# Unread matmuls in TensorE's waits, and M's halves ahead of the context's, in a perceiver layer on one Trainium2 core

## The chip, the cores and the metric

One Trainium2 chip, one of its cores. Five engines take part: TensorE (PE; its weight loads are listed as PEld), VectorE (DVE), ScalarE (ACT), GpSimd (POOL) and SyncE (SP, which here only issues DMAs). Each engine works through its own list of instructions in order, and they meet at semaphores: an instruction can add to one when it is done, and an engine can be told to wait until one has reached a value. The metric is the device time of one execution in microseconds (us); lower is better. The inputs are one fixed draw, and the host only lays arrays out.

## The reference

Three residual layers on x, 2 sequences of 512 tokens of 512 numbers:

```python
# 1. cross-attention over a context of 8192 rows per sequence, one weight W for both sides
xn = layernorm(x)
ex, eo = xn @ W.T + b, ctx @ W.T + b
x = x + softmax(ex @ eo.T) @ ctx
# 2. retention, 16 heads of 32, with xpos rotation and a decay mask, group norm and a gate
r = groupnorm((rotate(q) @ rotate(k).T * decay) @ v)        # q, k, v = layernorm(x) @ Wq, Wk, Wv + biases
x = x + (silu(layernorm(x) @ Wg + bg) * r) @ Wo + bo
# 3. mixture of 8 experts, 2 per token, 256 places per expert
xn = layernorm(x)
top2 = top_k(softmax(xn @ gate_w.T), 2)                     # places given out in token order; later ones drop
x = x + sum_over_2(gate * fc2(relu(fc1(xn) + b1)) + b2)
```

## The kernel before

Precision comes from splitting: a float32 operand becomes a rounded float16 "high" half, made by ACT as a scaled copy, and a float16 "low" half, the rest, which DVE makes right after by a subtraction. A product of two split operands is three matmuls (`three`, lines 72 to 74: high by high, high by low, low by high) that add up in one PSUM bank. There are eight banks, `bank[0]` to `bank[7]`, of 512 float32 columns. Every engine's list is written out by hand, and the order of the calls in `sync`, `gpsimd`, `scalar`, `vector` and `tensor` is the order of execution.

**First part, function `attention`.** The scores need only M, the product of W's transpose with W: (xn M) ctx' plus terms with the bias. So at the start PE forms M from W alone, in four row blocks e, each with four column blocks d: the high products of block 0 as soon as the first high half is there (line 1423), its mixed products (lines 1427 and 1429), then `three` for blocks 1 and 2. Ahead of block 3 it transposes the four normalized token tiles of sequence 0 (`norm_turn`, line 209: four transposes a tile, three banks, so the fourth tile waits for the low half of the first). After block 3 come 48 matmuls of one column for `u` (W's transpose times b). ACT makes M's high halves (line 764, semaphore `m_hi`), DVE its low ones (line 954, `m_lo`). Then PE forms Q = xn M for sequence 0 (48 matmuls of 512 columns, with the transposes of sequence 1's tiles in between; these wait for DVE's layer norm of sequence 1, whose statistics are line 165 and whose application is line 200), and for sequence 1 as soon as all its tiles are split. ACT turns each Q block into float32 (line 628) and a high half (line 631).

The context comes in 32 chunks of 512 rows, in a transposed form `ctx_t` and a natural one `ctx_n`, four pieces of 256 KB each, loaded by POOL's queue. `t_high` on ACT (line 599) and `t_low` on DVE (line 921) split the pieces of `ctx_t`; a piece's buffer is loaded again when its halves are made. Chunk 0 is split in the start, after the token tiles and before M's halves, on both engines; everything later on those two engines (the conversion of `u`, the layer norm of sequence 1, Q) stands behind it.

The main loop has 128 units (32 chunks by 4 token tiles) of 24 matmuls of 512 columns: scores three units ahead, then the softmax on DVE and ACT, a turn of the probabilities by DMA, and the product with `ctx_n`. From unit 73 the retention of sequence 0 is spread over the units.

Behind the loop stands the **drain**: retention of sequence 1, its gates, the output projection `out(4)` to `out(7)` (12 matmuls of 512 columns each, which need the gated values' low halves, line 1216), the layer norm for the experts with its transposes (`moe_turns`, line 209) and the router's logits (12 matmuls of 8 columns a tile; the last tile's in float32, line 1744). `head_means` (line 1620) sits between the first transposes.

**Second part, function `experts`**, behind a barrier of all engines. DVE finds each token's two experts (lines 2053 to 2065); PE counts places: one matmul with `ones` and `base` (line 2187), then, when DVE has set `chosen`, sixteen more (lines 2189 and 2192); DVE turns the counts into places and into one-hot rows `picked`; PE gathers expert 0's tokens with 64 matmuls of 256 columns (line 2201), ACT and DVE copy them out (lines 2016 and 2174), and the loop over 8 experts by 4 chunks of fc1 and fc2 begins. While it does this DVE also splits the first weight pieces (`lows`, line 2048), nine of them between the routing and the copies.

Of the kernel before, what the change touches and what calls it, by code (L numbers as in the profile page):

```python
# [15 lines left out]
F16 = mybir.dt.float16  # L16
# [6 lines left out]
P = 128  # L23
# [5 lines left out]
KD = D // P  # L29
# [40 lines left out]
def three(pe, out, left_hi, left_lo, right_hi, right_lo, first, last):  # L70

    pe.matmul(out, left_hi, right_hi, start=first, stop=False)  # L72
    pe.matmul(out, left_hi, right_lo, start=False, stop=False)  # L73
    return pe.matmul(out, left_lo, right_hi, start=False, stop=last)  # L74


def perceiver_layer(nc, t):
# [79 lines left out]
def wait(engine, sem, value):  # L157

    if not isinstance(value, int) or value > 0:
        engine.wait_ge(sem, value)  # L160
# [43 lines left out]
def norm_turn(pe, s, m, sem, i, n):  # L204

    pe.wait_ge(sem["xn"], n + 1)
    wait(pe, sem["xt_lo"], n - len(m) + 1)
    for k in range(KD):
        last = pe.transpose(m[n % len(m)][:, k, :], s["XN"][:, i, k * P:(k + 1) * P], s["ident"][:, :])
    last.then_inc(sem["xt_psum"], 1)  # L210
# [13 lines left out]
def batch_tiles(b):  # L224
    return range(b * SEQ_TILES, (b + 1) * SEQ_TILES)


def semaphores(nc, prefix, names):
    return {n: nc.alloc_semaphore(prefix + n) for n in names}
# [5 lines left out]
def attention(nc, t, s, arena):  # L235
# [59 lines left out]
    all_ones = arena.take([P])  # L295
# [45 lines left out]
    bank = s["banks"]  # L341
# [99 lines left out]
    sem = semaphores(nc, "a_", names)  # L441
# [151 lines left out]
    def scalar(act):  # L593
        def t_high(parity, k, count, chunk):

            act.wait_ge(sem[f"ct_in{k}"], 16 * (chunk + 1))
            if k == 0:
                wait(act, sem["score"], count - KD)
            act.activation(t_hi[:, parity * KD + k, :], ctx_t[:, k, :], ACT.Copy)\  # L599
               .then_inc(sem["ct_hi"], 1)  # L600
# [157 lines left out]
        for i in batch_tiles(0):  # L758
            norm_high(act, s, LN_BANKS, sem, i, i)
        for k in range(KD):  # L760
            t_high(0, k, k, 0)
        for k in range(KD):
            act.wait_ge(sem["m_psum"], k + 1)
            act.activation(w_hi[:, 3, k, :], bank[2 + k][:, :], ACT.Copy, scale=1 / W_SCALE)\
               .then_inc(sem["m_hi"], 1)
        act.wait_ge(sem["u_cols"], 1)
        act.activation(u_hi[:, :], u_cols[:, :], ACT.Copy).then_inc(sem["u_hi"], 1)
        norm_root(act, s, sem, batch_tiles(1), 1)
# [133 lines left out]
    def vector(dve):  # L902
# [15 lines left out]
        def t_low(parity, k, count, chunk):  # L918

            dve.wait_ge(sem["ct_hi"], count + 1)  # L920
            dve.tensor_tensor(t_lo[:, parity * KD + k, :], ctx_t[:, k, :],  # L921
                              t_hi[:, parity * KD + k, :], ALU.subtract).then_inc(sem["ct_lo"], 1)
# [25 lines left out]
        for i in batch_tiles(0):  # L948
            norm_low(dve, s, LN_BANKS, sem, i, i)
        for k in range(KD):  # L950
            t_low(0, k, k, 0)
        for k in range(KD):
            dve.wait_ge(sem["m_hi"], k + 1)
            dve.scalar_tensor_tensor(out=w_lo[:, 3, k, :], in0=bank[2 + k][:, :],
                                     scalar=1 / W_SCALE, in1=w_hi[:, 3, k, :],
                                     op0=ALU.mult, op1=ALU.subtract).then_inc(sem["m_lo"], 1)
# [5 lines left out]
        dve.tensor_copy(norm_b[:, 0:1], SMALL[:, 32:33]).then_inc(sem["norm_b"], 1)  # L962
        dve.wait_ge(sem["u_hi"], 1)
        dve.tensor_tensor(u_lo[:, :], u_cols[:, :], u_hi[:, :], ALU.subtract).then_inc(sem["u_lo"], 1)
        dve.wait_ge(sem[f"x_in{LT}"], 16)
        for i in batch_tiles(1):
            norm_stats(dve, s, sem, i)
# [450 lines left out]
            dve.tensor_tensor(row_lo[:, i, :], XN[:, i, :], row_hi[:, i, :], ALU.subtract)  # L1418

    def tensor(pe):  # L1420
        pe.wait_ge(sem["wx_hi"], 1)
        for d in range(KD):
            pe.matmul(bank[2 + d][:, :], w_hi[:, 4, 0, d * P:(d + 1) * P], w_hi[:, 4, 0, :],
                      start=True, stop=False)
        pe.wait_ge(sem["wx_lo"], 1)
        for d in range(KD):
            pe.matmul(bank[2 + d][:, :], w_hi[:, 4, 0, d * P:(d + 1) * P], w_lo[:, 4, 0, :],
                      start=False, stop=False)
            pe.matmul(bank[2 + d][:, :], w_lo[:, 4, 0, d * P:(d + 1) * P], w_hi[:, 4, 0, :],
                      start=False, stop=False)  # L1430
        for e in range(1, KD):
            if e == KD - 1:
                pe.wait_ge(sem["ident_in"], 16)
                for i in batch_tiles(0):
                    norm_turn(pe, s, LN_BANKS, sem, i, i)
            pe.wait_ge(sem["wx_lo"], e + 1)
            for d in range(KD):
                last = three(pe, bank[2 + d][:, :], w_hi[:, 4, e, d * P:(d + 1) * P],
                             w_lo[:, 4, e, d * P:(d + 1) * P], w_hi[:, 4, e, :],
                             w_lo[:, 4, e, :], False, e == KD - 1)  # L1440
                if e == KD - 1:
                    last.then_inc(sem["m_psum"], 1)
# [4 lines left out]
        for d in range(KD):  # L1447
            for e in range(KD):
                last = three(pe, SMALL[:, 16 + d:17 + d], w_hi[:, 4, e, d * P:(d + 1) * P],
                             w_lo[:, 4, e, d * P:(d + 1) * P], xb_hi[:, e:e + 1],  # L1450
                             xb_lo[:, e:e + 1], e == 0, e == KD - 1)
# [161 lines left out]
        def head_means(b):  # L1613
            if b == 0:
                pe.wait_ge(sem["head_in"], 64)
                pe.wait_ge(sem["gate"], 1)
            else:
                pe.wait_ge(sem["masked"], GH * TILES)
            pe.wait_ge(sem["sums"], b + 1)
            pe.matmul(bank[HEAD_BANK[b]][:, 0:2 * GROUPS], same_head, sums.rearrange("p a g -> p (a g)"),  # L1620
                      start=True, stop=True).then_inc(sem["head_psum"], 1)

        def out(i):
            b, c = i // QT, i % QT
            if b == 0:
                pe.wait_ge(sem["gate"], QT)
                pe.wait_ge(sem["means"], 1)
            else:
                pe.wait_ge(sem["gate"], TILES)
                pe.wait_ge(sem["ret"], TILES)  # L1630
            for g in range(GROUPS):
                if c == 0:
                    pe.wait_ge(sem["g_lo"], b * GROUPS + g + 1)
                last = three(pe, bank[OUT_BANK[i]][:, :], gated_hi[b][:, g, c * P:(c + 1) * P],
                             gated_lo[b][:, g, c * P:(c + 1) * P], w_hi[:, 4, g, :], w_lo[:, 4, g, :],
                             g == 0, g == GROUPS - 1)
            last.then_inc(sem["wo"], 1)
# [52 lines left out]
        def moe_turns(b, *tiles):  # L1690

            for i in tiles:
                norm_turn(pe, s, MOE_BANKS[b], moe, i, i)

        def logits(*tiles):

            for i in tiles:
                pe.wait_ge(moe["xt_lo"], i + 1)
                for k in range(KD):
                    three(pe, bank[LOGIT_BANK][:, i * EXPERTS:(i + 1) * EXPERTS],  # L1700
                          xt_hi[:, k, i * P:(i + 1) * P], xt_lo[:, k, i * P:(i + 1) * P],
                          s["gw_hi"][:, k, :], s["gw_lo"][:, k, :], k == 0, k == KD - 1)
# [23 lines left out]
        pe.wait_ge(sem["masked"], GH * TILES)  # L1726
        moe_turns(0, 0, 1)
        head_means(1)
        moe_turns(0, 2, 3)
        out(4)  # L1730
        out(5)
        pe.wait_ge(sem["gw_lo"], 1)
# [4 lines left out]
        pe.wait_ge(sem["means"], BATCH)  # L1737
        moe_turns(1, 4, 5, 6)
        logits(4)
        moe_turns(1, 7)  # L1740
        logits(5, 6)
        pe.wait_ge(moe["xt_hi"], TILES)
        for k in range(KD):
            pe.matmul(bank[LOGIT_BANK][:, (TILES - 1) * EXPERTS:TILES * EXPERTS], last_turned[:, k, :],
                      s["gw_s"][:, k, :], start=(k == 0), stop=(k == KD - 1))
    return sem, dict(sync=sync, gpsimd=gpsimd, scalar=scalar, vector=vector, tensor=tensor)


# [41 lines left out]
def experts(nc, t, s, arena):  # L1790
# [12 lines left out]
    ones = few.take([P], F16)  # L1803
# [28 lines left out]
    bank = s["banks"]  # L1832
# [33 lines left out]
    sem = semaphores(nc, "e_", names)  # L1866
# [316 lines left out]

    def tensor(pe):

        pe.wait_ge(sem["ones"], 1)
        pe.matmul(bank[2][:, 0:PICKS * EXPERTS], ones, base, start=True, stop=False)
        pe.wait_ge(sem["chosen"], 1)
        pe.matmul(bank[2][:, 0:PICKS * EXPERTS], before, chosen.rearrange("p n e -> p (n e)"),
                  start=False, stop=False)  # L2190
        for n in range(PICKS - 1):
            last = pe.matmul(bank[2][:, (n + 1) * EXPERTS:PICKS * EXPERTS], ones,
                             chosen[:, n:n + 1, :].to_broadcast([P, PICKS - 1 - n, EXPERTS]),
                             start=False, stop=(n == PICKS - 2))
# [89 lines left out]
        back(TILES - 1, 1)  # L2284

    return dict(sync=sync, gpsimd=gpsimd, scalar=scalar, vector=vector, tensor=tensor)


# [82 lines left out]
```

## Time and profile before

| | |
|---|---|
| time, median of 3 runs | 1253.68 us (1253.35 to 1255.87) |
| profiled execution, its own time | 1253.44 us |
| its span in the trace | 1251.7 us |
| PE busy | 1214.1 us, 97%, 7455 matmuls |
| DVE, ACT, POOL busy | 944.9, 672.7, 227.1 us |
| granted TensorE clock, mean | 0.99 of full speed |

How to read it: the span is that of the traced instructions; 1.74 us of the execution's time lie outside of it. A busy share is an average over very different stages, and matmuls are pipelined, so that a busy PE need not be at its peak. The granted clock is either at full speed (1.00, 2.4 GHz) or at half (0.50, 1.2 GHz); a mean between the two is a stretch with a change in it. In the strip of 40 slices it is below 0.9 in two neighbouring slices alone, 845 to 908 us.

### The profile page before, as it was taken

What the parts mean: (1) busy time and instruction counts of PE and PEld (TensorE: products, weight loads), DVE (VectorE), ACT (ScalarE), POOL (GpSimd) and SP (SyncE); (2) the same over time, 40 slices, a digit from 0 to 9 for tenths busy, and PEclk for the clock granted to TensorE, in tenths of its full rate; (3) what the DMA queues carried; (4) which work ended last, traced back from release to release, by engine and by line L of the source; (5) the groups of instructions that cost most, each with busy time, mean ns of one, the idle gap of its engine ahead of it and who ended that gap; (6) DMA issues with size and microseconds to landing.
All of it is one profiled execution on the core that took longest, in us unless ns stands there. A gap on an engine that the chain in (4) does not pass through costs nothing. (4 is left out here: it accounts for less than half of the span.)

```text
span 1251.7 us, 21203 instructions
## 1 busy us (share of the span) xinstructions
PE 1214.1 (97%) x7455; PEld 646.0 (52%) x7455; DVE 944.9 (75%) x2015; ACT 672.7 (54%) x1409; POOL 227.1 (18%) x357
## 2 busy tenths in 40 slices
PE   8999999999999999999999999987799999999998
PEld 4444444444444444444444434443567666666664
DVE  7588777777778878888987677997776656665667
ACT  5555555554444635454535463335467666666662
POOL 2222222222222112121222110111250000000023
PEclk9999999999999999999999999998799999999999
DMA  7277777977877647473645533212287577657764
GB/s 267 82 177 187 181 179 185 214 176 187 202 169 153 151 108 179 101 183 94 171 118 144 113 98 76 74 64 82 85 289 247 206 252 245 232 203 253 246 215 136
DMA packets 197081, 210.38 MB, mean 168 GB/s; under 512 B 159447, under 2 KB 159959, under 8 KB 188416
## 3 DMA queue, kind: packets, MB, share of 16 engines
q1 hardware_dynamic: 169568, 120.28, 36.2%
q0 software_dynamic: 26848, 87.91, 24.0%
q8 instruction: 50, 0.82, 0.3%
q10 hardware_dynamic: 576, 1.05, 0.2%
q14 instruction: 39, 0.32, 0.1%
HBM read 159.05 MB, written 14.16 MB: 138 GB/s over the span
## 5 line engine op out<-in xcount | busy, mean ns | idle before, releaser
L72 PE MATMUL bank<-arena_sb 128*128 128x512 f16 (+2 forms) x1840 | 634.8, 346 | 6.8 <-DVE arena_sb L921 3.1
L73 PE MATMUL bank<-arena_sb 128*128 128x512 f16 (+2 forms) x1840 | 634.5, 345 | 0.0
L74 PE MATMUL bank<-arena_sb 128*128 128x512 f16 (+2 forms) x1840 | 634.3, 345 | 0.0
L72 PEld LDWEIGHTS bank<-arena_sb 128*128 128x128 f16 x1840 | 180.0, 98 | 167.8 <-DVE arena_sb L921 4.6
L74 PEld LDWEIGHTS bank<-arena_sb 128*128 128x128 f16 x1840 | 180.0, 98 | 156.8
L73 PEld LDWEIGHTS bank<-arena_sb 128*128 128x128 f16 x1840 | 180.0, 98 | 155.1
L828 ACT ACTIVATE arena_sb<-arena_sb 128x1 f32<-128x1 f32 x128 | 26.0, 203 | 348.3 <-DVE arena_sb L1336 348.3
L2048 DVE SCALAR_TENSOR_TENSOR arena_sb<-arena_sb 128x512 f16<-128x512 f32 x256 | 158.1, 686 | 15.0 <-ACT arena_sb L1962 11.1
L507 POOL DMA_DIRECT2D arena_sb<-ctx_t x128 | 69.0, 539 | 540.4 <-DVE arena_sb L921 516.9
L1301 DVE SCALAR_TENSOR_TENSOR XN_sb<-XN_sb,arena_sb,bank 128x512 f32<-128x512 f32 x128 | 95.3, 745 | 69.7 <-PE bank L74 69.3
L2142 DVE TENSOR_TENSOR arena_sb<-arena_sb 128x1024 f16<-128x1024 f32 x32 | 39.2, 1225 | 89.9 <-ACT arena_sb L1991 89.9
L1328 DVE TENSOR_REDUCE arena_sb<-bank 128x1 f32<-128x512 f32 x128 | 87.8, 686 | 23.8 <-PE bank L74 23.7
L1313 DVE SCALAR_TENSOR_TENSOR arena_sb<-arena_sb 128x512 f16<-128x512 f32 x128 | 88.0, 687 | 18.7 <-ACT arena_sb L837 18.3
L921 DVE TENSOR_TENSOR arena_sb<-arena_sb 128x512 f16<-128x512 f32 x128 | 87.6, 686 | 16.2 <-ACT arena_sb L599 16.0
L927 DVE TENSOR_TENSOR arena_sb<-arena_sb 128x512 f16<-128x512 f32 x128 | 87.4, 685 | 1.1 <-ACT arena_sb L607 1.1
L831 ACT ACTIVATE arena_sb<-bank,arena_sb 128x512 f32<-128x512 f32 x128 | 85.7, 669 | 0.0
L1981 ACT ACTIVATE arena_sb<-bank,arena_sb 128x256 f32<-128x256 f32 x128 | 53.1, 470 | 59.9 <-PE bank L74 59.9
L1970 ACT ACTIVATE arena_sb<-arena_sb 128x512 f16<-128x512 f32 x128 | 69.9, 617 | 26.5 <-PE bank L74 26.5
L837 ACT ACTIVATE arena_sb<-arena_sb 128x512 f16<-128x512 f32 x128 | 80.6, 630 | 4.0
L599 ACT ACTIVATE arena_sb<-arena_sb 128x512 f16<-128x512 f32 x128 | 78.4, 615 | 0.0
L607 ACT ACTIVATE arena_sb<-arena_sb 128x512 f16<-128x512 f32 x128 | 78.4, 615 | 0.0
L1962 ACT ACTIVATE arena_sb<-arena_sb 128x512 f16<-128x512 f32 x128 | 69.6, 615 | 16.1 <-DMA arena_sb<-fc 16.1
(244 smaller groups left out, 1198.0 us busy)
## 6 DMA issues: line engine op xcount, KB each, us to landing
arena_sb<-fc SPq DMA_DIRECT2D x64, 1024.0 KB, 5.1
arena_sb<-ctx_t POOLq DMA_DIRECT2D x128, 256.0 KB, 4.3
arena_sb<-ctx_n POOLq DMA_DIRECT2D x128, 256.0 KB, 4.3
disp<-arena_sb SPq DMA_DIRECT2D x16, 256.0 KB, 4.9
expert_out<-arena_sb SPq DMA_DIRECT2D x7, 512.0 KB, 3.3
arena_sb<-w POOLq DMA_DIRECT2D x12, 256.0 KB, 4.9
arena_sb<-w POOLq DMA_DIRECT2D x2, 1024.0 KB, 10.4
arena_sb<-arena_sb SPq DMA_TRANSPOSE x128, 3.1
```

The costliest lines, as they stand in the source:

```text
L72: pe.matmul(out, left_hi, right_hi, start=first, stop=False)
L73: pe.matmul(out, left_hi, right_lo, start=False, stop=False)
L74: return pe.matmul(out, left_lo, right_hi, start=False, stop=last)
L599: act.activation(t_hi[:, parity * KD + k, :], ctx_t[:, k, :], ACT.Copy)\
L831: act.activation(prob[:, m, :], bank[m][:, :], ACT.Exp, bias=nbias[:, q:q + 1], accum_out=rows[:, q:q + 1]).then_inc(sem["prob"], 1)
L837: act.activation(weighed[:, m, 0:CHUNK], prob[:, m, :], ACT.Copy, scale=P_SCALE).then_inc(sem["p_hi"], 1)
L921: dve.tensor_tensor(t_lo[:, parity * KD + k, :], ctx_t[:, k, :], t_hi[:, parity * KD + k, :], ALU.subtract).then_inc(sem["ct_lo"], 1)
L927: dve.tensor_tensor(n_lo[:, parity * KD + k, :], ctx_n[:, k, :], n_hi[:, parity * KD + k, :], ALU.subtract).then_inc(sem["cn_lo"], 1)
L1301: dve.scalar_tensor_tensor(out=acc[:, here, :], in0=acc[:, here, :], scalar=alpha[:, q:q + 1], in1=bank[4 + m][:, :], op0=ALU.mult, op1=AL ...
L1313: dve.scalar_tensor_tensor(out=weighed[:, m, CHUNK:2 * CHUNK], in0=prob[:, m, :], scalar=P_SCALE, in1=weighed[:, m, 0:CHUNK], op0=ALU.mult ...
L1328: dve.reduce_max(cmax[:, q:q + 1], bank[m][:, :], AX).then_inc(sem["cmax"], 1)
L2048: dve.scalar_tensor_tensor(out=lo[:, par * KD + k, :], in0=raw[:, par, k, :], scalar=W_SCALE, in1=hi[:, par * KD + k, :], op0=ALU.mult, op ...
```

## The change

A helper `keep_warm` issues matmuls of a 128x128 float16 view of a constant with itself, into a bank that holds nothing at that time; nothing reads the result. It is called at five places in the first part (28 matmuls at the start, as soon as the constant of ones is set; 36 behind `head_means(1)`; 46 ahead of `out(4)`; 36 behind `logits(4)`) and at two in the second (40 at its begin, 12 behind the wait for `ones`): 198 matmuls. And ACT and DVE split M ahead of chunk 0 of the context; on DVE the context's low halves come after `u`'s as well.

```diff
+def keep_warm(pe, out, fp32, count):
+    data = fp32.bitcast(F16)
+    for _ in range(count):
+        pe.matmul(out, data[:, 0:P], data[:, 0:P], start=True, stop=True)
...
@@ scalar(act), first part
         for i in batch_tiles(0):
             norm_high(act, s, LN_BANKS, sem, i, i)
         for k in range(KD):
-            t_high(0, k, k, 0)
-        for k in range(KD):
             act.wait_ge(sem["m_psum"], k + 1)
             act.activation(w_hi[:, 3, k, :], bank[2 + k][:, :], ACT.Copy, scale=1 / W_SCALE)\
                .then_inc(sem["m_hi"], 1)
+        for k in range(KD):
+            t_high(0, k, k, 0)
         act.wait_ge(sem["u_cols"], 1)
         act.activation(u_hi[:, :], u_cols[:, :], ACT.Copy).then_inc(sem["u_hi"], 1)
@@ vector(dve), first part
         for i in batch_tiles(0):
             norm_low(dve, s, LN_BANKS, sem, i, i)
         for k in range(KD):
-            t_low(0, k, k, 0)
-        for k in range(KD):
             dve.wait_ge(sem["m_hi"], k + 1)
...
         dve.wait_ge(sem["u_hi"], 1)
         dve.tensor_tensor(u_lo[:, :], u_cols[:, :], u_hi[:, :], ALU.subtract).then_inc(sem["u_lo"], 1)
+        for k in range(KD):
+            t_low(0, k, k, 0)
         dve.wait_ge(sem[f"x_in{LT}"], 16)
@@ tensor(pe), first part
+        pe.wait_ge(sem["ones"], 1)
+        keep_warm(pe, bank[7][:, 0:P], all_ones, 28)
         pe.wait_ge(sem["wx_hi"], 1)
...
         moe_turns(0, 0, 1)
         head_means(1)
+        keep_warm(pe, bank[5][:, 0:P], s["ident"][:, :], 36)
         moe_turns(0, 2, 3)
+        keep_warm(pe, bank[5][:, 0:P], s["ident"][:, :], 46)
         out(4)
...
         logits(4)
+        keep_warm(pe, bank[2][:, 0:P], s["ident"][:, :], 36)
         moe_turns(1, 7)
@@ tensor(pe), second part
+        keep_warm(pe, bank[5][:, 0:P], s["ident"][:, :], 40)
         pe.wait_ge(sem["ones"], 1)
+        keep_warm(pe, bank[5][:, 0:P], s["ident"][:, :], 12)
         pe.matmul(bank[2][:, 0:PICKS * EXPERTS], ones, base, start=True, stop=False)
```

## Rows read from the trace of the kernel before

**Rows 1.** Busy time by stretch: PE, PEld, DVE, ACT, POOL, then PE's clock, DMA

```profile
100.00:150.00 50.00, 50.00 (x233) 22.67 (x232) 40.62 (x93) 27.26 (x64) 13.36 (x25) 1.00 0.73 180
950.00:1000.00 50.00, 50.00 (x354) 34.63 (x353) 31.73 (x47) 33.97 (x65) 0.00 (x0) 1.00 0.67 230
861.30:864.60 3.30, 0.20 (x2) 0.00 (x0) 2.20 (x5) 2.98 (x5) 0.00 (x0) 0.52 0.00 0
879.50:881.90 2.40, 0.46 (x12) 0.36 (x12) 2.30 (x6) 0.92 (x4) 0.00 (x0) 1.00 0.00 0
881.90:886.70 4.80, 3.61 (x36) 3.36 (x36) 2.79 (x6) 3.09 (x6) 0.00 (x0) 0.50 0.00 0
898.90:903.70 4.80, 4.80 (x45) 4.08 (x44) 3.63 (x8) 0.81 (x4) 3.89 (x4) 0.99 0.93 319
```

**Rows 2.** Timeline of PE in the first loads: start, length, line, operands, idle before

```profile
4.66 1.89 PE L1423 MATMUL bank<-w_hi_sb 128*128 128x512 f16 x4 [4.66 <-ACT w_hi_sb L751]
...
8.04 0.41 PE L1427 MATMUL bank<-w_lo_sb,w_hi_sb 128*128 128x512 f16 x1
...
14.11 1.47 PE L209 MATMUL bank<-ident_sb,XN_sb 128*128 128x128 f32 x12
16.22 0.63 PE L209 MATMUL bank<-ident_sb,XN_sb 128*128 128x128 f32 x4 [0.63 <-DVE xt_lo_sb L220]
...
21.36 0.38 PE L72 MATMUL bank<-xt_hi_sb,w_hi_sb 128*128 128x512 f16 x1 [0.61 <-DVE w_lo_sb L954]
...
35.03 0.39 PE L72 MATMUL bank<-xt_hi_sb,w_hi_sb 128*128 128x512 f16 x1 [0.23 <-DVE xt_lo_sb L220]
```

**Rows 3.** Timeline of POOL, DVE and ACT in the first loads

```profile
0.76 0.20 POOL L499 MEMSET arena_sb<- 128x128 f32 x1 [0.29 <-POOLq L2363]
...
7.09 1.36 DVE L932 SCALAR_TENSOR_TENSOR w_lo_sb<-arena_sb,w_hi_sb 128x512 f16<-128x512 f32 x2 [1.10 <-ACT w_hi_sb L751]
...
11.93 1.92 DVE L200 TENSOR_SCALAR XN_sb<-X_sb,mv_sb,rstd_sb 128x512 f32<-128x512 f32 x4
...
17.37 2.18 ACT L599 ACTIVATE arena_sb<-arena_sb 128x512 f16<-128x512 f32 x4
...
19.45 2.04 ACT L764 ACTIVATE w_hi_sb<-bank 128x512 f16<-128x512 f32 x4
...
23.42 2.47 DVE L165 BATCH_NORM_STATS2 stats_sb<-X_sb 128x6 f32<-128x512 f32 x4
...
26.51 0.67 ACT L628 ACTIVATE arena_sb<-bank,arena_sb 128x512 f32<-128x512 f32 x1
```

**Rows 4.** Timeline of PE in the drain

```profile
860.27 1.23 PE L209 MATMUL bank<-ident_sb,XN_sb 128*128 128x128 f32 x8 [2.60 <-DVE xt_lo_sb L220]
864.63 0.59 PE L72 MATMUL bank<-w_hi_sb,arena_sb 128*128 128x512 f16 x1 [3.13 <-DVE arena_sb L1216]
...
868.36 0.38 PE L72 MATMUL bank<-w_hi_sb,arena_sb 128*128 128x512 f16 x1
...
877.98 1.47 PE L209 MATMUL bank<-ident_sb,XN_sb 128*128 128x128 f32 x12
...
882.97 1.11 PE L209 MATMUL bank<-ident_sb,XN_sb 128*128 128x128 f32 x4 [2.52 <-DVE XN_sb L200]
...
884.77 1.88 PE L1744 MATMUL bank<-gw_s_sb,arena_sb 128*128 128x8 f32 x8
```

**Rows 5.** Timeline of DVE in the drain

```profile
866.40 1.47 DVE L1216 TENSOR_TENSOR arena_sb<-XN_sb,arena_sb 128x512 f16<-128x512 f32 x2
```

**Rows 6.** Timeline of DVE and PE at the routing

```profile
888.43 0.23 DVE L2053 TENSOR_REDUCE arena_sb<-bank 128x8 f32<-128x64 f32 x1 [3.71 <-PEq L132]
...
891.76 0.29 PE L2189 MATMUL bank<-arena_sb 128*128 128x128 f16 x1 [2.81 <-DVE arena_sb L2065]
...
894.10 9.52 PE L2201 MATMUL bank<-arena_sb,w_hi_sb 128*128 128x256 f16 x64 [1.23 <-DVE arena_sb L2076]
...
896.33 5.50 DVE L2048 SCALAR_TENSOR_TENSOR arena_sb<-arena_sb 128x512 f16<-128x512 f32 x9
```

## The prediction

> **What bounds the kernel now.** I read the page's busy shares first (PE 97%), then busy time and granted clock by stretch, then the timelines of PE, DVE and ACT around PE's waits. The two big loops leave PE no idle time and full speed: 50.00 of 50.00 us in both, clock 1.00 [rows 1]. So time won ahead of a loop moves the whole loop forward, and what can be won lies in three short stages: the first loads, the drain, the routing. In each the reader is to see two things: PE waits, and its clock falls to half behind a stretch without dense matmuls.
>
> At the start PE's first matmul is at 4.66, and eight matmuls of 512 columns lie between that and 8.04, 0.42 apart; from there 28 lie before 14.11, 0.217 apart [rows 2]. The first spacing is half speed, the second full. In the drain PE waits 2.60 and 3.13 us; the clock reads 0.52 from 861.3, and the first group of `out(4)` goes slowly [rows 1, 4]. Later PE has 0.46 us of work in 2.40, and then the clock is 0.50 up to 886.7 and on into the gather [rows 1]; the gather's 64 matmuls take 9.52 [rows 6], where the last 45 matmuls of that stretch take 4.80, 0.107 each [rows 1].
>
> The base is the profiled execution, 1253.44 us, whose span is 1251.7; the median of the runs is 0.24 above it. I subtract from 1253.44.
>
> **Price of a filler.** No row shows dense float16 matmuls of 128 columns. The spacing goes with the columns, 0.217 at 512 and 0.107 at 256 [rows 1, 2], which makes 0.054 at full speed and 0.107 at half. The nearest row with 128 columns is float32 transposes, 12 in 1.47 [rows 2], 0.11 each; that is the upper end. I take 0.054, as the fillers have the type of the first two.
>
> **Fill at the start, 28.** The ones are set at 0.96 [rows 3]. At half speed 28 take 3.0 us and end at about 4.0, 0.6 ahead of the first W half: cost nothing. The wait for W covers it; were it gone, 3.0 us would stand on the path. If the clock is up by 4.7, M's first three blocks save 8 x 0.207 = 1.65 and end at 12.45 instead of 14.11. W's third low half (7.09 + 0.68 = 7.8) is early enough, and token tile 0 is normalized at 12.4 [rows 3]. But DVE is with the other tiles until 13.85 (11.93 + 1.92) and some small operations more, so tile 0's low half ends at about 14.85, and the fourth tile's transposes, which wait for it, start at 14.9 instead of 16.22. M's last block (12 x 0.217) is done at about 18.0 instead of 19.3: 1.3 won.
>
> **M ahead of the context.** Now Q's start, 21.36, waits 0.61 for M's first low half [rows 2], which stands behind four context halves on ACT (2.18) and DVE. After the change ACT rounds each block as it comes (0.51 each [rows 3]); the last is high at 18.7 and low at 19.4 (a low half is 0.61, nine in 5.50 [rows 6]). PE is through with `u` at 20.75 - 1.3 = 19.4, so Q starts there, 1.95 early. What is late next: ACT does the context's high halves from 18.7 to 20.9, and `u`'s high half stands behind them. DVE idles from about 19.8 to 21.1, then `u`'s low half, then the four context lows (2.45), and the statistics of sequence 1 start at 23.65 instead of 23.42 [rows 3], 0.23 late. Behind them come the norm, ACT's three Q conversions (from 26.51 + 0.23, 1.24 a pair, so to 30.5), the high half of tile 5 and its low half at 31.9; PE's last transposes stand at 31.9 instead of behind Q's fourth block at 33.0; with 0.6 for each of transposes, high and low half, sequence 1's Q starts at 33.8 instead of 35.03 [rows 2]. So of 1.95 won at Q's start 1.2 are left, and PE waits for layer norms meanwhile. Without an early clock the same chain starts 1.3 later: statistics at 25.0, Q of sequence 1 at 35.1, a loss of 0.1. The reorder alone is worth nothing. **Start term: -1.2, ends -1.3 and +0.1.**
>
> The reload of `ctx_t` for chunk 1, four DMAs of POOL's queue, waits for the context's low halves and goes some 3 us later; two weight loads, a memset of the accumulator and the reload of `ctx_n` are queued behind it. Chunk 1 is wanted in the main loop only, over 10 us (48 matmuls) behind 33.8, so nothing waits.
>
> **Drain, 36 and 46.** PE is free at 857.67; 36 x 0.054 = 1.95 end at 859.6, ahead of the transposes at 860.27. 46 x 0.054 = 2.5 lie in the 3.13 us ahead of 864.63 [rows 4]. Both are covered, and PE is dense, so I let the clock stay at full. `out(4)` then waits for its low halves: the last is ready at 866.40 + 1.47 = 867.87 [rows 5], so its last group starts at 867.9 instead of 868.36. **-0.45**, carried by dense `out` work to the next transposes. At half speed before, the gated halves set the pace anyway: that is why so little is won.
>
> **Drain, 36.** PE is free at 880.45, 2.52 ahead of 882.97; 1.95 fit. The four transposes then take 0.6, as the fourth tile at 16.22 did [rows 2], instead of 1.11, but ACT's copy of that tile stands behind a table load and gains 0.2; the eight float32 matmuls take 0.95 instead of 1.88 [rows 4]. **-1.15**; if the clock falls in the small work here, nothing. PE then ends at 885.05 instead of 886.65. DVE waited for PE's sequencer up to 888.43 [rows 6], so the barrier opens at 886.8.
>
> **Routing, 40 and 12.** PE waits for `chosen`, 891.76 before, 890.15 now; so there are 3.3 us for 52 fillers. At full speed they take 2.8: covered, end 889.65. At half speed 5.6, to 892.4, and everything behind `chosen` is late by up to 2.2. Which? Between the last filler at about 882.1 and 886.8 PE has only transposes, 24 logits matmuls of 8 columns, the float32 ones and the barrier. The nearest rows are those of 877.98 to 881.9, transposes and small logits too, behind which the clock fell [rows 1, 4]. So I take it that it has fallen by 886.8 and rises during the 52. The chain behind `chosen` is then 0.5 to 1.9 late, while the gather at full speed takes 64 x 0.107 = 6.85 instead of 9.52. What is late next is DVE: its nine lows, 5.50, end 7.7 behind the barrier's old course (901.83 [rows 6]) and now at 900.2 plus that delay, 900.7 to 902.1; the copies behind them began at about 903.0, just ahead of the gather's end at 903.62. Against 903.0 - 1.6 this is -0.7 to +0.7: **0 beside the shift of 1.6**. With the clock held the copies start at 900.2 (DVE), **-1.2**.
>
> Sum: -1.2 - 0.45 - 1.15 + 0 = -2.8: **1250.6**.
>
> **Against it, from the skill.** The Trainium skill, TensorE: Matmul & The Clock Gate, section "Back-to-back issue gap", puts a sustained stream of pairs of weight load and matmul at about 81 ns for 128 columns. By an estimate from that page the fillers would overrun three of their gaps.
>
> **Rivals.** (a) *The clock holds through logits and barrier.* For: PE's wait there is shorter than with no filler at all. Against: the falls of the clock above [rows 1]. -1.2 more: 1249.4. (b) *The start gives nothing*: the clock rises no sooner than before, because the fill stops 0.6 short of real work. For: the reorder alone gives nothing by the chain above. Against: dense work starts at 1 instead of 4.66. 1250.6 + 1.2 = 1251.8; with (a)'s routing 1250.6. (c) *Fillers 1.5 times as far apart*, 0.08 each, midway between the two ends: 46 end 0.7 behind 864.63, 36 end 0.45 late, 52 take 4.2 and end 0.9 late; 2.0 lost, 1252.6 with the forecast's other terms. This is the course that the Trainium skill's figure above would give. (d) *Slower*: fillers at the upper end, 0.107 to 0.11, because the clock is at half or the weight loads set the pace. 36 then end at 861.5 and push the transposes; 46 push `out(4)` by 2.9; 36 push the last transposes by 1.4; 52 push `chosen` by 2.3: +6.6, against -5.2 of clock (the above and the gather's 2.4): 1254.8. It decides from about 0.09 a filler. Against it: the clock is at full up to the wait that the first 36 fill, as it fell only at the end of the next transposes, 8 in 1.23 [rows 4].
>
> **How the numbers follow.** Forecast 0.36, (a) 0.25, (b) 0.27, (c) 0.07, (d) 0.05. A measurement of this kernel can tell about 0.2%, 2.5 us, from no change: below 1251.2 is faster. The forecast lies there mostly (0.27 of 0.36), (a) always, (b) with (a)'s routing (0.1): 0.62 faster. Slower is (d): 0.05. The rest, 0.33, is the same. Range: low from (a) with 0.6 of spread (a quarter of that between the three runs), 1248.8; high takes (b) and (c) and stops short of (d): 1253.2. All but (d) are faster or the same.
>
> **What would show it.** In the changed profile: matmuls 0.217 apart from 4.7 on; Q's first matmul near 19.4, with a wait for DVE's layer norm near 27; the second sequence's Q near 33.8; clock 1.00 from 858 to about 882; fillers 0.054 apart; the last group of `out(4)` right behind its low half; the barrier 1.6 earlier against `out(7)`'s old course; at the routing fillers 0.107 apart at first, and the copies ended by DVE's lows and not by the gather. Wrong would make it: half speed in the first fillers of the drain, a filler ending after what it waits for, or a wait of PE in the main loop that takes the start's gain back.

## The result and the profile after

The changed kernel takes 1252.56 us (median of 21 runs, 1250.94 to 1253.86) against 1254.22 for the kernel before (21 runs, 1253.07 to 1256.04): a ratio of 0.9985, 95% interval 0.9978 to 0.9992. It is faster by 0.15%, less than the 0.2% called faster in the prediction. Its profiled execution took 1250.94, the shortest of the 21, with a span of 1249.2 against 1251.7. So the trace shows the change at its best, 2.5 us; the median shows 1.7. Where that 0.8 and the rest of the forecast went is what the experiments had to find. (The fills of the first part stand at four places, not at five as the section on the change has it; 198 is their number.)

PE's timeline in the first loads of the changed kernel (start, length, engine, line, operation, operands, count, idle before):

```profile
1.02 3.17 PE L81 MATMUL bank<-arena_sb 128*128 128x128 f16 x28 [1.02 <-POOL arena_sb L506]
...
4.79 1.88 PE L1432 MATMUL bank<-w_hi_sb 128*128 128x512 f16 x4 [0.61 <-ACT w_hi_sb L758]
...
13.42 1.47 PE L216 MATMUL bank<-ident_sb,XN_sb 128*128 128x128 f32 x12
15.52 0.63 PE L216 MATMUL bank<-ident_sb,XN_sb 128*128 128x128 f32 x4 [0.63 <-DVE xt_lo_sb L227]
...
19.91 0.38 PE L72 MATMUL bank<-xt_hi_sb,w_hi_sb 128*128 128x512 f16 x1
...
34.48 0.39 PE L72 MATMUL bank<-xt_hi_sb,w_hi_sb 128*128 128x512 f16 x1 [0.24 <-DVE xt_lo_sb L227]
```

The 28 fillers take 3.17 us, 0.107 apart: half speed, ended at 4.19. The first four matmuls behind them still take 1.88, and only from 6.5 on are they 0.22 apart; before, that was from 8.04 on [rows 2]. The speed is read from the spacing here: the profile's clock column shows 1.00 from 1 to 13 us in every profile of this document, also where these matmuls are 0.42 apart. The token tiles' transposes in M ("M's transposes" below) come at 13.42 instead of 14.11, those of the fourth tile at 15.52 instead of 16.22, sequence 1's Q at 34.48 instead of 35.03 [rows 2]: 0.55 won.

PE's timeline from the last tile's turn of q to the last logits:

```profile
837.50 0.66 PE L1545 MATMUL bank<-ident_sb,arena_sb 128*128 128x128 f32 x4 [2.05 <-DVE arena_sb L1068]
...
851.15 0.22 PE L72 MATMUL bank<-arena_sb 128*128 128x128 f16 x1 [1.02 <-DVE arena_sb L1108]
...
856.97 2.17 PE L81 MATMUL bank<-ident_sb 128*128 128x128 f16 x36
859.71 1.23 PE L216 MATMUL bank<-ident_sb,XN_sb 128*128 128x128 f32 x8 [0.57 <-DVE xt_lo_sb L227]
...
860.77 2.73 PE L81 MATMUL bank<-ident_sb 128*128 128x128 f16 x46
...
867.37 0.39 PE L72 MATMUL bank<-w_hi_sb,arena_sb 128*128 128x512 f16 x1
...
879.33 2.17 PE L81 MATMUL bank<-ident_sb 128*128 128x128 f16 x36
...
881.99 0.66 PE L216 MATMUL bank<-ident_sb,XN_sb 128*128 128x128 f32 x4 [0.49 <-DVE XN_sb L207]
...
883.46 1.06 PE L1756 MATMUL bank<-gw_s_sb,arena_sb 128*128 128x8 f32 x8 [0.23 <-ACT arena_sb L906]
```

The first line is a wait of 2.05 us which the prediction passed over; more of it below. The fillers of the drain are 0.056 apart ((2.73 - 0.22) / 45), full speed. The last group of `out(4)` starts at 867.37 instead of 868.36, the four transposes take 0.66 instead of 1.11, the float32 logits 1.06 instead of 1.88 [rows 4].

PE and then DVE at the routing, DVE's copies in the kernel before, and the windows of the changed kernel around it (columns as in [rows 1]):

```profile
886.31 4.69 PE L81 MATMUL bank<-ident_sb 128*128 128x128 f16 x52 [1.79 <-PEq L139]
...
890.89 0.22 PE L2203 MATMUL bank<-arena_sb 128*128 128x128 f16 x1
...
892.86 7.16 PE L2215 MATMUL bank<-arena_sb,w_hi_sb 128*128 128x256 f16 x64 [1.24 <-DVE arena_sb L2088]
```

```profile
886.31 0.23 DVE L2065 TENSOR_REDUCE arena_sb<-bank 128x8 f32<-128x64 f32 x1 [2.57 <-PEq L139]
...
889.28 0.29 DVE L2077 TENSOR_TENSOR arena_sb<-arena_sb 128x128 f16<-128x128 f32 x1
...
895.09 5.50 DVE L2060 SCALAR_TENSOR_TENSOR arena_sb<-arena_sb 128x512 f16<-128x512 f32 x9
900.50 1.42 DVE L2186 CAST arena_sb<-bank 128x256 f16<-128x256 f32 x4
```

```profile
903.00 1.42 DVE L2174 CAST arena_sb<-bank 128x256 f16<-128x256 f32 x4 [1.17 <-PE bank L2201]
```

```profile
884.00:886.00 2.00, 0.52 (x5) 0.43 (x4) 0.00 (x0) 0.00 (x0) 0.00 (x0) 1.00 0.00 0
886.00:888.00 2.00, 1.69 (x24) 1.72 (x25) 1.66 (x14) 1.17 (x3) 0.20 (x1) 0.79 0.02 4
888.00:890.00 2.00, 2.00 (x22) 2.00 (x20) 1.93 (x18) 2.00 (x5) 0.00 (x0) 0.50 0.04 8
890.00:892.00 2.00, 1.62 (x29) 1.52 (x27) 1.09 (x4) 2.00 (x5) 0.00 (x0) 0.85 0.00 0
```

DVE passes the barrier at 886.31 instead of 888.43 [rows 6]. The clock holds through the barrier and falls behind it, while PE is already running fillers without a gap; by 892 it is up again. `chosen` is written at 889.57 (889.28 + 0.29), but its matmul starts at 890.89, behind the last filler. Then the gather runs at full speed, 7.16 instead of 9.52 [rows 6], and gains little by it: the copies start when DVE's nine lows are through, where before they waited 1.17 for the gather. From barrier to copies it is 14.19, before 14.57 (888.43 to 903.00).

### The profile page after: what moved, and what is told of

It is laid out like the page before. It is cut to its first block and busy times, and to the rows that moved or that the text cites. A ratio compares the mean times of both kernels' runs of the same rounds, so it can differ in the third digit from the quotient of the medians.

```text
span 1249.2 us, 21599 instructions
## 1 busy us (share of the span) xinstructions
PE 1222.4 (98%) x7653; PEld 656.3 (53%) x7653; DVE 947.4 (76%) x2015; ACT 673.1 (54%) x1409; POOL 227.3 (18%) x357
```

## The experiments

The twelve were timed four to a chip (e1 to e4, e5 to e8, e9 to e12), against runs of the kernel before on the same chip. Its medians there were 1253.94, 1255.14 and 1254.36, and 1254.22 beside the changed kernel, so between groups the ratios are safer than the times. In the code cuts e2, e3, e4 and e10 start from the kernel before, the others from the changed kernel; lines left out are marked by dots. One table from their profiles, by which most of them are read (us). "Tail" is the time from the last tile's turn of q to the next group that waits for DVE; "gather" is the gather's length; "rank matmul" (the first that waits for `chosen`) and "copies" count from the barrier; the rest are starts.

| kernel | M's transposes | Q of sequence 1 | tail | barrier | rank matmul | gather | copies |
|---|---|---|---|---|---|---|---|
| before | 14.11 | 35.03 | 13.65 | 888.43 | 3.33 | 9.52 | 14.57 |
| changed | 13.42 | 34.48 | 13.65 | 886.31 | 4.58 | 7.16 | 14.19 |
| e1_order | 14.65 | 35.72 | 13.65 | 889.32 | 3.33 | 9.61 | 14.66 |
| e2_start | 12.59 | 33.69 | 15.01 | 888.58 | 3.33 | 9.58 | 14.64 |
| e3_drain | 14.13 | 35.05 | 13.65 | 886.88 | 3.32 | 8.64 | 13.69 |
| e4_routing | 14.19 | 35.11 | 13.65 | 888.56 | 4.72 | 7.16 | 14.33 |
| e5_noroute | 13.08 | 34.36 | 14.88 | 887.68 | 3.32 | 9.81 | 14.86 |
| e6_route28 | 13.18 | 34.23 | 15.00 | 887.38 | 3.32 | 8.83 | 13.79 |
| e7_start33 | 12.93 | 33.98 | 14.99 | 887.12 | 5.61 | 7.16 | 15.40 |
| e8_best | 13.51 | 34.43 | 13.64 | 886.23 | 3.32 | 9.91 | 14.96 |
| e9_tail | 12.91 | 34.19 | 13.65 | 886.03 | 4.58 | 7.16 | 14.19 |
| e10_before_tail | 15.33 | 36.25 | 13.65 | 890.27 | 3.33 | 9.82 | 14.88 |
| e11_tail_route | 13.20 | 34.49 | 13.65 | 886.34 | 3.33 | 7.16 | 13.23 |
| e12_tail_nostart | 14.08 | 35.01 | 13.65 | 886.84 | 5.36 | 7.16 | 14.96 |

**One part at a time.** The reorder alone:

```diff
-        keep_warm(pe, bank[7][:, 0:P], all_ones, 28)
...   the fills of 36, 46, 36, 40 and 12 as well
```

> Only the order of the splits is changed (M's halves ahead of the context's), no fillers. My theory: the reorder alone is worth nothing, since ACT's context halves then hold up the conversion of u, and with it the layer norm of sequence 1. Q starts near 20.6 instead of 21.36, the statistics of sequence 1 near 25.0 instead of 23.42, and sequence 1's Q at 35.1 as before: time +0.1 us, within 0.3 of before. Rival: Q's earlier start lasts, sequence 1's Q comes 0.7 us earlier and the time falls by 0.7.

Measured 1254.56, ratio 1.0001 (0.9992 to 1.0010). In its profile DVE in the first loads:

```profile
22.81 0.16 DVE L969 TENSOR_TENSOR arena_sb<-arena_sb 128x4 f16<-128x4 f32 x1 [1.19 <-ACT arena_sb L774]
...
25.30 2.46 DVE L172 BATCH_NORM_STATS2 stats_sb<-X_sb 128x6 f32<-128x512 f32 x4
```

The full spacing came late (from 9.3 on, with no edit ahead of it), so that M's transposes are 0.54 behind [rows 2]. Sequence 1's Q is 0.69 behind: the reorder itself cost 0.15. DVE waits 1.19 for ACT's last conversion, and the statistics stand behind that and the context's halves, at 25.30 instead of 23.42 [rows 3]. The chain is the one foretold.

The start's fill alone, in the old order:

```diff
+        keep_warm(pe, bank[7][:, 0:P], all_ones, 28)
...   no other line of the change
```

> Only the 28 fillers at the start, old order of the splits. My theory: the fillers carry the whole gain of the start: the clock rises 1 to 3 us earlier, M ends earlier by 0.5 to 1.3, and with the old order the whole chain of splits moves with it: sequence 1's Q 0.5 to 1.2 earlier, time -0.5 to -1.2 us. Rival: without the reorder Q still waits behind the context's halves at about 21.3 and the fillers give less than 0.2.

Measured 1252.66, ratio 0.9993 (0.9984 to 1.0002): not clear of no change. PE in the first loads and around the last turn of q, and below it the same turn in the kernel before:

```profile
12.59 1.47 PE L216 MATMUL bank<-ident_sb,XN_sb 128*128 128x128 f32 x12
...
33.69 0.39 PE L72 MATMUL bank<-xt_hi_sb,w_hi_sb 128*128 128x512 f16 x1 [0.24 <-DVE xt_lo_sb L227]
...
836.70 0.66 PE L1545 MATMUL bank<-ident_sb,arena_sb 128*128 128x128 f32 x4 [2.05 <-DVE arena_sb L1068]
...
851.71 0.22 PE L72 MATMUL bank<-arena_sb 128*128 128x128 f16 x1 [0.85 <-DVE arena_sb L1108]
```

```profile
838.06 0.66 PE L1536 MATMUL bank<-ident_sb,arena_sb 128*128 128x128 f32 x4 [2.06 <-DVE arena_sb L1061]
...
851.71 0.22 PE L72 MATMUL bank<-arena_sb 128*128 128x128 f16 x1 [1.02 <-DVE arena_sb L1101]
```

Here the fill gave more than forecast: Q of sequence 1 is 1.34 early, and so is the turn of q (836.70 against 838.06). At 851.71 nothing is left. The window between shows why:

```profile
838.00:840.00 2.00, 2.00 (x7) 0.63 (x5) 1.97 (x5) 0.00 (x0) 0.00 (x0) 0.50 0.51 123
```

PE waits 2.05 us for DVE and starts again, and then the clock goes to half in the middle of dense matmuls. The kernel before has the same wait, and its clock did not fall there. This profile is one of the long runs: of the eleven, six took 1252.4 to 1252.7 and five 1253.7 to 1254.3, and no trace shows one of the six.

The drain's three fills alone:

```diff
+        keep_warm(pe, bank[5][:, 0:P], s["ident"][:, :], 36)
+        keep_warm(pe, bank[5][:, 0:P], s["ident"][:, :], 46)
+        keep_warm(pe, bank[2][:, 0:P], s["ident"][:, :], 36)
```

> Only the three groups of fillers in the drain (36, 46, 36). My theory: the clock holds through out(4) and the last transposes: out(4)'s last group 0.45 earlier, the barrier 1.6 earlier, the gather still partly at half speed (about 9.5 us): time -1.6 us, or -0.9 where the clock falls before the last logits. Rival: the barrier waits for ACT or DVE, and only 0.5 remain.

Measured 1252.25, ratio 0.9988 (0.9979 to 0.9997). DVE and PE at the routing:

```profile
886.88 0.23 DVE L2063 TENSOR_REDUCE arena_sb<-bank 128x8 f32<-128x64 f32 x1 [2.57 <-PEq L139]
...
890.20 0.29 PE L2199 MATMUL bank<-arena_sb 128*128 128x128 f16 x1 [2.81 <-DVE arena_sb L2075]
...
892.54 8.64 PE L2211 MATMUL bank<-arena_sb,w_hi_sb 128*128 128x256 f16 x64 [1.23 <-DVE arena_sb L2086]
...
900.57 1.42 DVE L2184 CAST arena_sb<-bank 128x256 f16<-128x256 f32 x4 [0.30 <-PE bank L2211]
```

The barrier is 1.55 early. Without fillers there, the rank matmul follows its operand at once, part of the gather runs at full speed (8.64), and the copies come another 0.88 early (13.69 against 14.57): its span is that of the changed kernel's profile, 1249.2, without the start. This was one of its shorter runs, 1251.01 of 1250.49 to 1254.47.

The routing's fills alone:

```diff
+        keep_warm(pe, bank[5][:, 0:P], s["ident"][:, :], 40)
+        keep_warm(pe, bank[5][:, 0:P], s["ident"][:, :], 12)
```

> Only the 52 fillers at the routing. My theory: they start at half speed and end 1 to 2 us behind the moment at which the choice of experts is ready, so that what the gather wins (7.1 us instead of 9.5) goes to that delay and to DVE's nine lows: copies between 902.0 and 903.6 instead of 903.0, time -0.2 us, between -1.0 and +0.6. Rival: the gather's 2.4 us come through whole.

Measured 1254.68, ratio 0.9998 (0.9989 to 1.0008). The rank matmul is 1.39 late, the gather 2.36 shorter, the copies 0.24 earlier. The trade is even.

**The routing and the start within the whole.** The changed kernel without its routing fills:

```diff
-        keep_warm(pe, bank[5][:, 0:P], s["ident"][:, :], 40)
-        keep_warm(pe, bank[5][:, 0:P], s["ident"][:, :], 12)
```

> The changed kernel without its 52 fillers at the routing; start, reorder and drain as changed. Theory A (these fillers cost time beside the others: in the changed kernel they ran past the moment at which `chosen` was ready, 889.57, and its matmul came 1.27 late): `chosen`'s matmul right behind its operand, the gather's 64 matmuls in 8 to 9.5 us, the copies 2.6 to 3.1 ahead of the kernel before; 0.3 to 0.9 us faster than the changed kernel, about 1251.9 by median, ratio to before near 0.998. Rival B (the full-speed gather is worth it): the gather back at 9.5, copies only 2.1 ahead, as the barrier; 0.4 slower than the changed kernel, 1253.

Measured 1251.56, ratio 0.9974 (0.9962 to 0.9985). By median 1 us below the changed kernel, as theory A says; but its profiled run, the longest of seven, shows B's course: gather 9.81, copies at 14.86. What the other six did no trace shows. The same profile says something of the start:

```profile
4.64 1.04 PE L1432 MATMUL bank<-w_hi_sb 128*128 128x512 f16 x4 [0.45 <-ACT w_hi_sb L758]
...
13.08 1.50 PE L216 MATMUL bank<-ident_sb,XN_sb 128*128 128x128 f32 x12 [0.50 <-DVE XN_sb L207]
```

The first matmul behind the fill is at full speed, and M's three blocks are through at 12.4, but PE then waits 0.50 for DVE, which began to normalize the tiles at 12.37 and not at 11.93 [rows 3].

Fewer fillers:

```diff
-        keep_warm(pe, bank[5][:, 0:P], s["ident"][:, :], 40)
+        keep_warm(pe, bank[5][:, 0:P], s["ident"][:, :], 20)
-        keep_warm(pe, bank[5][:, 0:P], s["ident"][:, :], 12)
+        keep_warm(pe, bank[5][:, 0:P], s["ident"][:, :], 8)
```

> The changed kernel with 20 and 8 fillers at the routing instead of 40 and 12. At half speed 28 take 3.0 us, which fits in the 3.26 between the barrier and `chosen` (886.31 to 889.57). Theory A (lateness of `chosen` is the whole loss): its matmul is on time, the clock rises still before the gather, so the gather takes about 7.2 and DVE's nine lows set the copies about 1.2 earlier than in the changed kernel: fc1 near 899.9, 1.2 us faster than the changed kernel, about 1251.4. Rival B (the clock needs the longer stretch of dense work): the fill ends on time, but the clock is still at half in the gather, 8.6 to 9.5: 0.4 to 0.9 faster than the changed kernel, as with no fillers there. Rival C: no difference, 1252.6.

Measured 1251.52, ratio 0.9968 (0.9956 to 0.9980). The rank matmul is on time and the clock is up by 891; then PE waits 1.52 for DVE's first picks, the clock falls again in the first us of the gather (0.80 from 893 to 894), and the gather takes 8.83. That is rival B's gather, by another fall than B says; the median is A's (1251.4), and the start's gain was lost in this profile too (tail 15.00).

A longer fill at the start:

```diff
-        keep_warm(pe, bank[7][:, 0:P], all_ones, 28)
+        keep_warm(pe, bank[7][:, 0:P], all_ones, 33)
```

> The changed kernel with 33 fillers at the start instead of 28: at 0.113 each (28 took 3.17) they end at 4.76, as the first W half lands, instead of 4.19, so that PE has no wait of 0.6 there. Theory A (the wait of 0.6 between the last filler and real work keeps the clock at half for longer): full speed from 4.8 to 5.2 instead of 6.5, M's transposes at 12.5 to 12.9 instead of 13.42, sequence 1's Q at 33.9 to 34.0 instead of 34.48; 0.5 us faster than the changed kernel. Rival B (when the clock rises is chance within some us, whatever the wait): rise anywhere from 4.8 to 8, median as the changed kernel's, within 0.3 of 1252.6.

Measured 1252.34, ratio 0.9977 (0.9967 to 0.9987). Here Q came early, at 33.98, but the next kernel has the same 33 and a wait of only 0.1, and its first matmuls were 0.42 apart up to 6.5, as in the changed kernel; and e5_noroute had full speed at once behind a wait of 0.45. So A falls. This profile also shows the routing at its worst:

```profile
887.12 5.71 PE L81 MATMUL bank<-ident_sb 128*128 128x128 f16 x52 [1.79 <-PEq L139]
...
892.73 0.31 PE L2203 MATMUL bank<-arena_sb 128*128 128x128 f16 x1
...
894.88 7.16 PE L2215 MATMUL bank<-arena_sb,w_hi_sb 128*128 128x256 f16 x64 [1.23 <-DVE arena_sb L2088]
```

All 52 fillers at half speed: 5.71, the rank matmul 2.28 late, the copies 0.83 later than before although the gather runs at full speed.

Old order, 33 at the start, the drain's fills, 28 at the routing:

```diff
-        for k in range(KD):
-            act.wait_ge(sem["m_psum"], k + 1)
...   ACT's and DVE's loops back in the old order; 20 and 8 at the routing
-        keep_warm(pe, bank[7][:, 0:P], all_ones, 28)
+        keep_warm(pe, bank[7][:, 0:P], all_ones, 33)
```

> Old order of M's and the context's halves, 33 fillers at the start, the drain's three fills as changed, 28 fillers at the routing. If the parts add up as they did alone (start 0.5 to 1.3 and no 0.15 for the reorder, drain 1.6, routing on time and at full speed 0.9 to 1.2): 3.0 to 4.1 us below the kernel before, ratio 0.9968 to 0.9976, and 1.2 to 1.8 below the changed kernel. Rival (what one part wins is lost to the clock at another, as the fill at the routing lost it behind the drain's): ratio 0.9985, as the changed kernel.

Measured 1251.38, ratio 0.9965 (0.9953 to 0.9977). The ratio lies just beyond the range of the sum (0.9968 to 0.9976) and its interval covers it; the gain on the changed kernel by median is 1.2, the low end. But in its profile the 28 ran at full speed, ended 1.1 us ahead of `chosen`, and the gather was at half, 9.91. One count cannot suit both clocks.

**The wait that the change left open.**

```diff
                 growth(i)
+                if i + 2 == TILES:
+                    pe.wait_ge(sem["ret"], TILES - 2)
+                    keep_warm(pe, bank[5][:, 0:P], s["ident"][:, :], 34)
                 turn(i + 1, "q")
```

> The changed kernel with a fourth fill in the drain: 34 fillers in PE's wait of 2.05 us ahead of the last tile's turn of q (837.50 in the changed kernel's profile), behind a wait for a semaphore that is long set. In four of the profiles with a start fill PE's clock fell to half within 2 us behind this wait, and 1.2 to 1.4 us were lost by 852; in the profiles of the kernel before and of the changed kernel it did not fall. Theory A (the start's gain arrives, and in many runs is lost again at this wait): clock 1.00 from 837 to 852 with the fill, 13.65 from the turn of q to the next group after DVE's lows, and 0.7 to 1.3 below the changed kernel by median: 1251.3 to 1251.9, ratio about 0.9975. Theory B (the fall is an accident of those profiles): median as the changed kernel's, 1252.6, ratio 0.9985. Theory C (the fillers are in the way there): later than 1252.8.

Measured 1250.86, ratio 0.9974 (0.9965 to 0.9983), 1.7 below the changed kernel by median, more than theory A has, and 1.4 by the ratios (0.0011 of 1254). PE around the turn, and the clock behind it from 838 to 840:

```profile
835.00 2.06 PE L81 MATMUL bank<-ident_sb 128*128 128x128 f16 x34
...
837.22 0.66 PE L1545 MATMUL bank<-ident_sb,arena_sb 128*128 128x128 f32 x4 [0.15 <-DVE arena_sb L1068]
...
850.87 0.22 PE L72 MATMUL bank<-arena_sb 128*128 128x128 f16 x1 [1.02 <-DVE arena_sb L1108]
```

```profile
838.00:840.00 2.00, 2.00 (x10) 0.90 (x10) 2.00 (x5) 0.51 (x1) 0.00 (x0) 1.00 0.44 66
```

The wait is down from 2.05 to 0.15, the clock stays, and the stretch takes 13.65. The two intervals still overlap a little (the changed kernel's begins at 0.9978), and the two were not timed on one chip. The mean granted clock of each run is on record as well: 0.999 in three of the changed kernel's 21 runs (1250.94, 1251.05 and 1251.61), 0.996 or 0.997 in the other 18; here 0.998 or 0.999 in 8 of 11. A mean does not say where the clock fell, but with it and the trace theory A is well borne out.

The same fill in the kernel before:

```diff
+                    keep_warm(pe, bank[5][:, 0:P], s["ident"][:, :], 34)
...   nothing else of the change
```

> The kernel before with nothing but the 34 fillers ahead of the last tile's turn of q. Its times so far lie in two heaps, near 1253.3 and near 1255.5. Theory A (the upper heap is the fall of the clock behind this wait, 1.2 to 1.4 us): the upper heap goes down to 1254.1 or joins the lower; median near 1253.3, ratio 0.999. Theory B (the heaps come from somewhere else, the routing or the first loads): median and spread as before, ratio 1.000.

Measured 1253.94, ratio 0.9998 (0.9989 to 1.0007), spread from 1252.77 to 1255.93 as before. A falls: without the start's fill this wait shows no cost, and the kernel's spread comes from elsewhere. Its profiled run was a long one, 1255.6:

```profile
15.33 1.47 PE L216 MATMUL bank<-ident_sb,XN_sb 128*128 128x128 f32 x12
...
839.27 0.66 PE L1543 MATMUL bank<-ident_sb,arena_sb 128*128 128x128 f32 x4 [0.15 <-DVE arena_sb L1068]
...
865.85 0.58 PE L72 MATMUL bank<-w_hi_sb,arena_sb 128*128 128x512 f16 x1 [3.13 <-DVE arena_sb L1223]
```

M's transposes are 1.22 late, as the full spacing came later; the barrier is 1.84 late, so another 0.6 was lost behind this point.

Both routing gaps filled, each with what fits at half speed:

```diff
-        keep_warm(pe, bank[5][:, 0:P], s["ident"][:, :], 40)
+        keep_warm(pe, bank[5][:, 0:P], s["ident"][:, :], 20)
-        keep_warm(pe, bank[5][:, 0:P], s["ident"][:, :], 12)
+        keep_warm(pe, bank[5][:, 0:P], s["ident"][:, :], 8)
         last.then_inc(sem["loc_psum"], 1)
+        keep_warm(pe, bank[5][:, 0:P], s["ident"][:, :], 12)
...   and the 34 ahead of the turn of q
```

> The changed kernel with the fourth fill of the drain (34), 20 and 8 fillers at the routing instead of 40 and 12, and 12 more behind the rank matmuls, in the 1.2 us that PE waits for the first picks of the gather. At half speed 28 end with `chosen`, and 12 take 1.28. Theory A (the clock fell in the gather of the run with 28 since PE waited there): full speed through the gather, 7.2, copies set by DVE's lows; 0.8 to 1.2 below the run with the tail's fill and 52 at the routing, ratio near 0.9965. Theory B (40 in two pieces hold no clock): gather at 8.6 to 9.9, a ratio as with 28 alone, 0.997.

Measured 1249.98, ratio 0.9965 (0.9952 to 0.9979), all runs between 1249.52 and 1250.11. PE and DVE:

```profile
886.34 3.15 PE L81 MATMUL bank<-ident_sb 128*128 128x128 f16 x28 [1.79 <-PEq L139]
...
889.67 0.23 PE L2206 MATMUL bank<-arena_sb 128*128 128x128 f16 x1
...
890.26 0.83 PE L81 MATMUL bank<-ident_sb 128*128 128x128 f16 x12
...
891.92 7.16 PE L2219 MATMUL bank<-arena_sb,w_hi_sb 128*128 128x256 f16 x64 [0.84 <-DVE arena_sb L2091]
...
899.57 1.42 DVE L2189 CAST arena_sb<-bank 128x256 f16<-128x256 f32 x4
```

The rank matmul on time, the gather at 7.16 and the copies at 13.23 behind the barrier, set by DVE: both prizes at once, for the first time. It is 0.9 below e9_tail on the same chip, and the copies come 0.96 sooner behind the barrier (13.23 against 14.19). Its time is the lowest of all, 2.6 below the changed kernel by median, in five runs; by the ratio e8_best, on another chip, is level with it (0.9965).

The start taken away, with the tail's fill kept:

```diff
-        keep_warm(pe, bank[7][:, 0:P], all_ones, 28)
...   ACT's and DVE's loops back in the old order
+                    keep_warm(pe, bank[5][:, 0:P], s["ident"][:, :], 34)
```

> The changed kernel with the fourth fill of the drain, but without the 28 fillers at the start and with the old order of M's and the context's halves. Theory A (with the tail's clock held the start is worth what its profiles showed at sequence 1's Q, 0.55 to 1.3): 0.6 to 1.3 above the run with the tail's fill and the start. Theory B (the start is worth nothing): same median as that run, within 0.3.

Measured 1252.82, ratio 0.9991 (0.9982 to 1.0000): 2.0 above e9_tail, the run with the start. That is more than theory A has. In the two profiles the barrier differs by 0.81 (886.84 and 886.03), as Q of sequence 1 does; the other 0.77 lie in the routing, where the clock fell before the barrier and the 52 fillers ran 0.78 longer.

## Why the prediction was right in sign and off in size

**Price and cover of a filler: right.** 0.056 at full and 0.107 at half speed, against 0.054 and 0.107. Rivals (c) and (d) needed 0.08 and more. The Trainium skill, TensorE: Matmul & The Clock Gate, section "Back-to-back issue gap", puts a stream of pairs of weight load and matmul at about 81 ns for 128 columns; this trace does not agree, 46 such pairs in 2.73 us. By an estimate from that figure four of the fills, not three, would have overrun: the first 36 of the drain too, 2.9 in 2.60.

**The reorder is worth nothing: right**, 0.15 lost in e1_order against 0.1. From the fourth tile's transposes to sequence 1's Q it is 18.81 in the old order (16.22 to 35.03 before) and 18.96 in the new (15.52 to 34.48 in the changed kernel).

**Drain: right.** The last group of `out(4)` went 0.99 early, 0.56 of it from the start: -0.43 against -0.45. The last transposes and logits: -2.12 at the barrier, less 0.56 and 0.43, is -1.13 against -1.15. e3_drain alone has -1.55 for both.

**Start term: mis-sized.** -0.55 in the profile, not -1.2. The step that failed is "if the clock is up by 4.7": full spacing came at 6.5, so the fourth tile's transposes started at 15.52 and not at 14.9; behind them the chain ran as foretold. Eight profiles with a fill at the start have sequence 1's Q between 0.54 and 1.34 early, 0.80 in the mean. In e2_start, where full spacing came by about 5, M's transposes were at 12.59 and the fourth tile's at 14.87, against 12.45 and 14.9 forecast, so this part of the working held where its condition came. In e5_noroute the condition came too, and only 0.67 was won: DVE normalized the tiles 0.44 later than in the trace the prediction read, a term it had fixed at 12.4. The prediction took the favourable end for the value. The Trainium skill, same page, section "What you observe", lets the moment vary by about 500 ns from run to run; the runs here vary by some 2 us, from 4.64 in e5_noroute to 6.7 in e8_best.

**"Time won ahead of a loop moves the whole loop forward": true of the loops, and a step short.** PE is not without waits near them (1.14 ahead of 55.68 and 1.61 ahead of 746.65 before), but they are as long after the change (1.15 and 1.60). The gain reached the last turn of q whole (837.50 against 838.06). The step left out was the wait of 2.05 between the loops and the drain, which was in the trace of before and was not priced, as no edit touched it. In four of the six profiles with a start fill and no fill there, the clock fell behind it and 1.23 to 1.36 us went, the whole start term or more. With that wait filled the median is lower by 1.7, or 1.4 by the ratios. That this is the largest piece of what is missing at the median is argued from these numbers and the runs' mean clocks; no trace shows a median run of the changed kernel. Why the fall came only in the profiles that reached this wait earliest (before 837.4; none of the six that came later) is open: no run changed that moment alone, and one profile alone (e9_tail, 837.22) has the fill and comes that early.

**Routing, 0 beside the shift: right for the profile by another course, and too narrow.** The prediction had the clock down by 886.8 and rising in the fillers; it was up until 887, fell under the fillers and rose again before 892. The routing gave -0.38 (14.19 against 14.57), with `chosen` 1.25 late where 0.5 to 1.9 was allowed. In e7_start33 and e12_tail_nostart it was 2.28 and 2.03, and the copies 0.83 and 0.39 later than before. Rival (a) did not come either: the clock held through the barrier, but its 1.2 went with the fall behind it.

In the profile, by these differences, the sum is -0.55 - 0.43 - 1.13 - 0.38 = -2.49, and the span fell by 2.5. The forecast, 1250.6, is 0.3 below that execution and 2.0 below the median. Of the 2.0, 0.8 is the base, as the profiled execution of before (1253.44) was one of its shorter ones (median 1254.22); the other 1.2 fits what the profiles of e5_noroute to e7_start33 show, a fall at the turn of q, and late fillers at the routing, in a part of the runs. The median lies in the stated range, near its upper end, which rivals (b) and (c) had set, and almost on (c)'s 1252.6. That is chance: (c)'s slower fillers did not come. And "faster", to which the prediction gave 0.62, was missed.

## What to carry to other kernels

Price every wait behind the one you shorten, also those that no edit touches: a shift may turn a harmless wait into a fall of the clock, and a gain measured at its source may be gone 800 us later. Where the clock at a fill is not known, size it so that it ends in time at half speed, and put the rest into the next gap; 28 and 12 beat 52 by 0.9 here. A profile is one draw: the changed kernel's was the best of its 21 runs.

## What had not been expected of the hardware

The clock can fall while PE is dense again: in e2_start PE's wait ended at 836.70 and the clock went to half before 838; in the changed kernel fillers had run from 886.31 on when it fell before 888. In e6_route28 it fell a second time in the gather, behind a wait of 1.52. And behind the same wait of 2.05 us it fell in four profiles and not in six.
